# Fused attention and expert layer on one core: the order in which stacked keys and queries are fetched

## What was changed

The steps that fetch stacks are listed one by one and placed anew. In a body, unit 0's keys stay at item 8 and its queries follow at item 11, unit 1's keys come at item 14 and its queries at item 2 of the next unit; unit 2's and unit 3's keys and queries are put eight and four items apart, where they had stood together. In the list ahead of the loop, units 2 and 3 are spread over units 0 and 1, and the loads of the rest of x, of the expert weights and of the blank rows ("IN") are moved later and reordered. Within a fetch the four DMAs of the high part are issued ahead of the four of the low part, and for keys the first four wait only until the high part is made. The marks have a semaphore for each pair of heads, and the E items of a pair wait for their own; the first marks of all are issued half by SyncE, half by ScalarE.

```diff
-            7: swap(0) + split(0, 0), 8: [("SK", 1, 0, 1), ("SK", 1, 1, 1)], 9: split(0, 1) + split(0, 2), 10: p(5),
-            12: [("SK", 1, 0, 0), ("SK", 1, 1, 0)]}
+            7: swap(0) + split(0, 0), 8: stack(0, 1), 9: split(0, 1) + split(0, 2), 10: p(5), 11: stack(0, 0), 14: stack(1, 1)}
...
-def both(g):
-
-    return [("SK", 1, g, which) for which in (1, 0)]
+def stack(g, *which):
+
+
+    return [("SK", 1, g, w) for w in which]
...
-                6: laid(0), 7: laid(1), 8: laid(2), 10: both(2)})))
+                2: stack(1, 0), 6: laid(0), 7: laid(1), 8: laid(2), 11: stack(2, 1), 15: stack(2, 0)})))
...
-    own = {6: both(3), 8: laid(3)}
+    own = {3: stack(3, 1), 8: laid(3), 11: stack(3, 0)}
...
-    steps += [("P", 1, 0, 5)] + both(0) + both(1) + laid(*range(NG))
+    steps += [("P", 1, 0, 5)] + stack(0, 1, 0) + stack(1, 1, 0) + laid(*range(NG))
...
-    extra = merge(output_steps(1, 0, True), {2: both(2), 9: both(3), 12: [("IN", 0, 0, 0)]})
+    extra = merge(output_steps(1, 0, True), {2: stack(2, 1), 9: stack(2, 0), 12: stack(3, 1)})
...
-    steps += frame(1, 1, maxima_of(1, 2), merge(output_steps(1, 1, False), {6: [("IN", 0, 0, 1)], 12: [("IN", 0, 0, 2)]}))
+    steps += frame(1, 1, maxima_of(1, 2), merge(output_steps(1, 1, False), {2: stack(3, 0), 11: [("IN", 0, 0, 0)], 14: [("IN", 0, 0, 2)], 17: [("IN", 0, 0, 1)]}))
...
-        mrow_in = [sem(f"mrow_in{i}") for i in range(2)]
+        mrow_in = [[sem(f"mrow_in{i}{j}") for j in range(2)] for i in range(2)]
...
-            eng.wait_ge(split_chain, SPLIT_STEPS * (2 * bb + 2 - which))
-            for j in range(2):
-                for a in halves:
-                    h = G * g + 2 * j + a
-                    for r in range(2):
+            made = SPLIT_STEPS * (2 * bb + 2 - which)
+            for r in range(2):
+                if r == 0 or which:
+                    eng.wait_ge(split_chain, made if r or not which else made - 1)
+                for j in range(2):
+                    for a in halves:
+                        h = G * g + 2 * j + a
...
+        def shift_rows(eng, b, n, g, half, pairs):
+
+            s, used = slot_of(b, n)
+            eng.wait_ge(left[s], used + 1)
+            for j in pairs:
+                for a in range(2):
+                    row, at = TILE_ROWS * a + SHIFT_AT, 16 * a + 8 * j
+                    eng.dma_start(stq[g][row:row + 2, j, 512 * half:512 * half + 512],
+                                  mrow[at:at + 8, half, :]).then_inc(mrow_in[half][j], 16)
...
-                        shift_rows(b, n, g, m)
+                        shift_rows(sp, b, n, g, m, (0,) if steps is before and g == 0 and m == 0 else (0, 1))
...
-                    if m in (0, E_HALF):
-
-                        pe.wait_ge(mrow_in[half], 64 * (NG * (b + db) + g + 1))
+                    if m in (0, 1, E_HALF, E_HALF + 1):
+
+                        pe.wait_ge(mrow_in[half][heads[0] // 2], 32 * (NG * (b + db) + g + 1))
...
+                    if kind == "MT" and steps is before and g == 0 and m == 0:
+                        shift_rows(act, b, n, g, m, (1,))
...
-                            dve.wait_ge(mrow_in[m], 64 * u)
+                            for j in range(2):
+                                dve.wait_ge(mrow_in[m][j], 32 * u)
```

More of the change, by code:

```diff
@@ L669, in _ @@
                 sp.dma_start(dst[:, :], src).then_inc(w_in, 16)
[L671 to L679, removed]
             def bring(m):
```

## The program it belongs to

```python
q, k, v = (heads of x @ Wq, x @ Wk, x @ Wv)          # 16 heads, width 8
q, k = rope(q), rope(k)
scores = where(causal, q @ k.T / sqrt(8), -inf)
x = layernorm(x + (softmax(scores) @ v).merge_heads() @ Wo)
g = softmax(x @ Wr);  w, idx = top_k(g, 2);  w = w / sum(w)
expert_out[e] = relu(x @ W1[e]) @ W2[e]              # W1[e]: 128x512
x = layernorm(x + sum over the two chosen experts of w * expert_out)
```

## The kernel as it stood

| | us |
|---|---|
| median of 3 runs | 846.68 |
| lowest, highest run | 840.5, 851.87 |
| profiled execution, its own time | 840.39 |
| span of that execution | 838.6 |
| TensorE busy (PE) | 721.7 (86%) |
| TensorE weight loads (PEld) | 447.9 (53%) |
| VectorE busy (DVE) | 548.6 (65%) |
| ScalarE busy (ACT) | 432.4 (52%) |
| GpSimd busy (POOL) | 249.7 (30%) |

### One profiled run, no edit

One profiled execution on the slowest core, in us unless ns is written; L12 is line 12 of the kernel. 1 busy time (PEld: TensorE's weight loads), 2 busy tenths in 40 slices (PEclk: granted clock), 3 DMA queues, 4 the chain that ended last, 5 costly groups with the idle time before them and its releaser, 6 DMA issues.

```text
span 838.6 us, 19048 instructions
## 1 busy us (share of the span) xinstructions
PE 721.7 (86%) x7222; PEld 447.9 (53%) x7222; DVE 548.6 (65%) x928; ACT 432.4 (52%) x538; POOL 249.7 (30%) x292
## 2 busy tenths in 40 slices
PE   7489988699998797999988799998998989999780
PEld 5244444344454443455444345454445989999780
DVE  7488777567868675877876567858771536323553
ACT  1025663456556353655553456546677556665440
POOL 8300004000305620012364000405400635776561
PEclk9569999999999988999997889979999999999886
DMA  2432700412200132330011413100302222335422
GB/s 88 101 52 45 205 28 13 76 28 50 46 2 22 34 59 46 52 53 2 6 50 29 74 21 52 35 2 21 135 4 58 74 59 72 100 87 168 135 73 84
DMA packets 45048, 49.00 MB, mean 58 GB/s; under 512 B 6848, under 2 KB 35520, under 8 KB 44960
## 3 DMA queue, kind: packets, MB, share of 16 engines
q1 hardware_dynamic: 39744, 36.31, 20.0%
q0 software_dynamic: 4544, 9.38, 3.2%
q10 hardware_dynamic: 672, 2.10, 0.8%
HBM read 16.99 MB, written 13.47 MB: 36 GB/s over the span
## 4 chain that ended last, share of the span: by engine, by line
PE 55%; DVE 13%; ACT 7%; SPq 6%; issue 6%; POOL 6%; DMA 5%; ACTq 1%; POOLq 0%; DVEq 0%
PE opsum L796 13%; PE slot L876 10%; DVE negm L1147 8%; PE slot L954 7%; PE slot L849 7%; ACT probs L1052 5%; PE opsum L969 4%; PE slot L969 4%; POOL x_rows L1420 3%; SPq L652 3%; SPq L655 2%; PE slot L893 2%; PE slot L860 1%; PE slot L887 1%; DMA stq<-parts 1%
## 5 line engine op out<-in xcount | busy, mean ns | idle before, releaser
L1052 ACT ACTIVATE probs<-slot 128x1024 f32<-128x1024 f32 (+1 forms) x320 | 298.2, 939 | 284.7 <-PE slot L887 176.8
L1147 DVE TENSOR_REDUCE negm<-slot 128x2 f32<-128x1024 f32 (+2 forms) x320 | 353.6, 1116 | 118.4 <-PE slot L860 95.8
L796 PE MATMUL opsum<-probs,vaug 128*32 128x256 f32 (+3 forms) x2304 | 187.0, 410 | 2.6 <-ACT probs L1052 2.6
L1437 POOL DMA_INDIRECT y_rows<-xT,xins x78 | 81.3, 1042 | 111.9 <-DVE xT L1209 101.7
L849 PE MATMUL slot<-early,stq 62*128 62x512 f32 (+3 forms) x384 | 80.3, 448 | 34.5 <-DMA stq<-parts 16.3
L876 PE MATMUL slot<-stq,early 64*128 64x512 f32 (+3 forms) x384 | 79.4, 437 | 8.8 <-DVE negm L1147 4.7
L954 PE MATMUL slot<-xinT,parts 128*128 128x128 f32 x624 | 85.2, 281 | 1.3 <-DVE xinT L1197 1.1
L876 PE MATMUL slot<-stq,stk 64*128 64x512 f32 (+3 forms) x384 | 80.8, 447 | 5.4 <-DVE tsin L1118 4.8
L849 PE MATMUL slot<-stk,stq 62*128 62x512 f32 (+3 forms) x384 | 75.9, 422 | 10.8 <-DVE tsin L1118 4.9
L796 PEld LDWEIGHTS opsum<-probs,vaug 128*32 128x32 f32 x2304 | 50.6, 110 | 56.0 <-issue 42.1
L954 PEld LDWEIGHTS slot<-xinT,parts 128*128 128x128 f32 x624 | 77.9, 196 | 2.7 <-DVE xinT L1197 2.2
(11 more groups left out here) (177 smaller groups left out, 780.3 us busy)
## 6 DMA issues: line engine op xcount, KB each, us to landing
stq<-parts SPq DMA_DIRECT2D x120, 64.0 KB
xins<-x_rows SPq DMA_DIRECT2D x78, 65.0 KB, 1.9
stk<-parts SPq DMA_DIRECT2D x64, 64.0 KB
early<-parts SPq DMA_DIRECT2D x56, 64.0 KB
yk<-y_rows SPq DMA_DIRECT2D x6, 512.0 KB, 4.8
stq<-mrow SPq DMA_DIRECT2D x128, 4.0 KB
w1s<-in_L_ffn_W_dram SPq DMA_DIRECT2D x1, 2048.0 KB, 9.8
x_rows<-blank SPq DMA_DIRECT2D x30, 65.0 KB, 2.3
```

The costliest lines, as they stand in the source:

```text
L796: mm = nc.tensor.matmul(opsum[half][32 * h:32 * h + 32, 512 - w + first:512 - w + last], vaug[g][:, j, h, :], probs[k % RING][:, bank, col ...
L1052: nc.scalar.activation(probs[m % RING][:, :, 0:wide], slot[s][:, :, 0:wide], ACT.Exp, scale=SCALE).then_inc(left[s], 1)
L1147: nc.vector.tensor_reduce(dst, src, AX.X, ALU.max, negate=True).then_inc(left[s], 1)
L1437: nc.gpsimd.indirect_dma_start(y_rows, bass.IndirectOffsetOnAxis(ap=xin[k % XB][:, D:D + 1].bitcast(U32), axis=0), y[k % YB], None).then_i ...
```

## Timing with the edit

The kernel now needs 3.1% less time.

The kernel after took 818.88 us (median of 4 runs, 816.84 to 823.55) against 844.83 us before (median of 4, 840.5 to 851.87): a ratio of 0.969, with a 95% interval from 0.961 to 0.978, some 26 us faster. The profiled execution of after took 823.55 us, with a span of 821.8 us and a mean granted clock of 0.919.

A forecast was written before the change was run, and what follows sets the result against it. The prediction took TensorE's chain, with its waits for unit 0's queries, to set the end: 15 + 1 + 1 = 17 us off 846.7, about 830 us. It forecast 830.5 us, range 819 to 841 us.

The forecast's parts named there:

- The place and the mechanism: SyncE, each body: unit 0's queries sent behind its own keys start about 7.2 us earlier, at about 149, landing near 159 us.
- the sum's first term, "15 us": TensorE, first M item of unit 0 of the next batch, three bodies: nearly all 16.3 us of waits go, say 15.
- The discount: VectorE and ScalarE may take up some of what TensorE's waits had hidden, which would leave 10 to 12 us.
- The start: The 13.4 us wait at the start shrinks by about 1 us at most; marks on two queues give up to 1.2.
- The feared other side: SyncE, three bodies: fetches among the marks hold up marks, 39 us, ending about 869 us; slower by over 2%: 0.07.

## Looking back

### Why the prediction was right in direction and too small in size

The main cause of the outcome is that the wait for unit 0's queries went, which was paid three times at the head of the next batch (16.3 us), and with it the slow matmuls that each such wait left behind it (8.6 us). With only the order of the fetches changed, so that unit 0's queries go out directly behind its own keys, the kernel took 821.0 us, 0.968 of the time before; with the whole change it took 818.9 us, 0.969, some 26 us less than before, where 17 were forecast, and just under the range of 819 to 841 us.

- **The place and the mechanism were right.** The prediction said that SyncE sends unit 0's queries behind the keys of two units though they were ready sooner, and that queries sent from about 149 us would land in time. They went out from 147.64 to 153.55 us, and the wait of TensorE, 16.3 us in three pieces before, has no row any more.
- **The step that failed is the sum's first term, "15 us".** It counted the wait's idle time alone, and put what the wait does to the work behind it at nothing. The clock had fallen in the wait, so the first matmuls behind it took 0.69 and 1.72 us where they take 0.44 and 0.96 at the higher level, 2.4 GHz. Between VectorE's copies of the marks ahead of each wait and behind it the three stretches shrank by 24.8 us: 16.2 of waiting and 8.6 of slow work behind it. Matmuls put into the wait, with the wait for the queries left in place, showed that this is the clock: in the third body the same 170 matmuls took 13.4 us at a granted clock of 1.00 in place of 18.1 at 0.65, and the work behind the three waits took 39.6 us in place of 48.2, as in the kernel after. The Trainium skill ("TensorE: Matmul & The Clock Gate", section "HAM oscillation — how this bites in real kernels") says that a wait for a DMA can let TensorE's clock drop so that the next piece of compute starts at half rate; the traces here agree, with 1.72 for 0.96 us.
- **The discount was wrong.** The prediction let VectorE and ScalarE take back part, down to 10 or 12 us. They did not: behind the place of the old wait TensorE waited 0.3 us at most for another engine, in each of the three bodies.
- **A second cause was missed.** The prediction gave the order of the four high and four low parts inside a fetch no share in the waits in the loop. With that order alone the kernel took 824.2 us, 0.978 of the time before: sixteen key fetches in the first body went out in 12.1 us in place of 14.4, and the waits fell from 16.3 to 5.5 us. The two causes do not add, since either shortens the same wait: with everything but the new order of units 0 and 1 the kernel took 829.6 us.
- **The start was about right.** About 2 us were expected from it; the last marks of unit 2, ahead of the first body, came 1.7 us sooner.
- **The feared other side did not come.** Fetches that now lie among the marks were to hold those up; no wait of TensorE for the marks has a row after the change.

What stays open: away from these stretches, the profiled execution after took 11.6 us more than the one before, in pieces where the granted clock was lower for the same work (31.3 us at 0.88, 28.1 at 1.00). With the new order alone such losses were 2.4 us. The profiled execution before took 4.4 us less than its kernel's median and the one after 4.7 us more, so most of the 11.6 may come from which executions were profiled; that is not shown. No run here tells what sets these losses off, so how much of the 8.6 us is kept in a whole run is less sure than that it is won behind the wait: with the wait filled by matmuls the whole run gained 0.5% (0.1 to 0.9%).

### What to carry to other kernels

A wait of TensorE costs its idle time and also the slower matmuls behind it: look at the granted clock and at the same matmuls' durations right behind the wait, and put both into the sum (here 16.3 + 8.6 us). Where one queue issues transfers one after the other, ask for each what is needed first: the queries of the unit that is next were ready and stood behind the keys of the one after. A change with several parts that shorten the same wait is not the sum of its parts, so one of them alone (0.968 or 0.978 here) may be all that is needed.

### What the hardware showed that was not expected

- SyncE's time to issue a DMA depended on the order of the DMAs. With each head's high and low part in turn, sixteen key fetches of 64 KB took 14.38, 13.48 and 13.49 us in the three bodies; with four high parts and then four low parts they took 12.07, 11.55 and 11.90, and the median fetch of keys into `early` fell from 713 to 674 ns. The cause is open.
- What a wait cost behind it did not follow its length. In the kernel before, waits of 6.8, 5.1 and 4.3 us were followed by 2.0, 1.7 and 4.9 us of lost time at a lower granted clock. With the old order of units 0 and 1 put back into the kernel after, a wait of 2.4 us was followed by 4.9 us lost (granted clock 0.50, the level of 1.2 GHz, for the first 6.3 us) and one of 2.1 us by none; with matmuls filling the wait in the kernel before, 1.7 us of wait left in the third body cost nothing behind it. So the price is read from the rows behind each wait and not from the wait.
